# A 5x5 depthwise convolution over pixel patches on four column tiles, with the steps in order of image bands

### What does this kernel compute?

```python
x = a + softmax(q k^T / sqrt(C)) v * Wp          # attention along each image row; B, C, H, W = 8, 128, 64, 64
qkv = einsum('oc,bchw->bohw', w_qkv, x)          # 384 channels = 16 heads x (q, k, v) x 8
dw  = conv5x5(qkv, w_dw, padding 2, groups=384)  # one 5x5 kernel for each channel
agg = grouped 1x1 of dw: w_pw is [48, 8, 8]
ms  = concat(qkv, agg)                           # 32 heads of 8 query, key, value channels
kv  = relu(k)^T [v, 1]                           # summed over all pixels of an image
out = relu(q) kv[:, :8] / (relu(q) kv[:, 8] + eps)
return x + batchnorm(w_proj out)
```

### Which lines change?

The convolution now takes patches of 8 rows by 16 columns. A partition of the staged data holds one pixel of such a patch, the columns in pairs. For each of four column tiles a window of 96 partitions holds the 8 rows by 8 columns around four output columns (partitions 0 to 63) and the two rows below and above (64 to 95). It is put together by 18 DMAs straight from DRAM, 8 of them issued by ScalarE; zeros at the image's border are set once. One plain fp32 matmul of 96x32 weights and 256 columns makes 32 output pixels of a patch, four such matmuls a channel, on the four column tiles. The splits of taps and pixels are gone. The steps of the first stage go through the images' bands of 8 rows in the order band, image; its copy to the stage and its x1 halves are written in the new order of pixels, and its key-value sums stay in PSUM for all images. The aggregated queries are stored by ScalarE in four DMAs a head, in the order that the third stage loads. The key-value product of the second stage uses column tiles as well.

```diff
-BLOCKS = 3 * ROWS
+BR, BC = 8, 16
+BLOCKS = W // BC
+ROW = TILES * D
+RUN = D * 4
+BAND = 2 * SET_TILES * D
+PAIR_ROWS = 2 * BR
+LANES = 4 * PAIR_ROWS + 2 * PAIR_ROWS
...
 def load_taps(sp, args, keep, h, s):
-    for first in range(0, P, QUADRANT):
-        ...
+    sp.dma_start(keep["bands"][s][0:LANES, :], args["bands"][bass.ds(s * HEADS + h, 1), :, :].rearrange("g p t -> (g p) t")).then_inc(keep["taps_loaded"][s], 16)
...
 # phase_a, tile_out
-            copy(stage[...].rearrange("p (g t d) -> p g t d", g=GROUPS, d=D)[:, :, STEP_TILES * jc + t, :],
+            copy(stage[...].rearrange("p (g t d i) -> p g t d i", g=GROUPS, t=BLOCKS, i=UNROLL)[:, :, t, :, jc],
                  src[:, 0:QKV].rearrange("p (g d) -> p g d", d=D))
...
 # phase_a, x1 halves
-                    act.copy(x1_hi[:, jb % 2, :], x1[:, jb, :]).then_inc(x1_hi_done, 1)
+                    act.copy(blocked(x1_hi[:, jb % 2, :]), by_row(x1[:, jb, :])).then_inc(x1_hi_done, 1)
...
 # phase_b
+        window = [sb(f"window{s}", [P, QUADS, TILES * D]) for s in range(KINDS)]
...
+        def load_core(sp, h, s):
+            for g, skip, pairs in ((1, 0, 4), (2, 0, 4), (3, 0, 3), (0, 1, 3)):
+                row = (2 * g - 1 + skip) * PAIR_ROWS
+                sp.dma_start(window[s][half(g, skip * PAIR_ROWS, pairs * PAIR_ROWS), g, :],
+                             raw_rows(raw_dram, h, s, row, 0, [[ROW, pairs * PAIR_ROWS], [1, ROW]])).then_inc(core_loaded[s], 16)
+
+        def load_edges(act, h, s):
+            for g, skip, pairs in ((1, 0, 4), (2, 0, 4), (3, 0, 3), (0, 1, 3)):
+                for side, row, to, frm in ((0, 0, 0, BAND), (1, PAIR_ROWS - 4, BAND, 0)):
+                    act.dma_start(window[s][edge(g, side, 4 * skip, 4 * pairs), g, to:to + ROW - BAND],
+                                  raw_rows(raw_dram, h, s, (2 * g - 1 + skip) * PAIR_ROWS + row, frm,
+                                           [[PAIR_ROWS * ROW, pairs], [ROW, 4], [1, ROW - BAND]])).then_inc(edge_loaded[s], 16)
+
+        def load_sides(sp, h, s):
+            for g, pair, row, to, frm in ((0, 0, P - PAIR_ROWS, RUN, 0), (3, 3, 0, 0, RUN)):
+                runs = window[s][:, g, :].rearrange("p (i t) -> p i t", i=SETS)[:, :, to:to + 3 * RUN]
+                sp.dma_start(runs[half(g, pair * PAIR_ROWS, PAIR_ROWS)],
+                             raw_rows(raw_dram, h, s, row, frm, [[ROW, PAIR_ROWS], [4 * RUN, SETS], [1, 3 * RUN]])).then_inc(side_loaded[s], 16)
+                for side, first, at, move in ((0, 0, 0, BAND), (1, PAIR_ROWS - 4, 2, -BAND)):
+                    sp.dma_start(...)
...
                 for c in range(2):
-                    for m in range(3):
-                        pe.matmul(out, hankel_hi[k][:, c, at], raw_hi[k][:, c, :, tiles], start=m == 0, stop=False)
-                        pe.matmul(out, hankel_hi[k][:, c, at], raw_lo[k][:, c, :, tiles], start=False, stop=False)
-                        mm = pe.matmul(out, hankel_lo[k][:, c, at], raw_hi[k][:, c, :, tiles], start=False, stop=m == 2)
+                    d = 2 * k + c
+                    for g in range(QUADS):
+                        pixels = window[s][0:LANES, g, :].rearrange("p (i c t) -> p i c t", c=D, t=4)[:, :, d, :]
+                        at = d * QUADRANT
+                        mm = pe.matmul(ps_dw[k % 2][g * QUADRANT:(g + 1) * QUADRANT, c, :], bands[s][0:LANES, at:at + QUADRANT],
+                                       pixels, start=True, stop=True)
...
-            def taps_upper(h, s, k): ...      # ScalarE and VectorE splits gone
-            def raw_upper(h, s, k): ...
-            def split_lo(h, s, k): ...
...
+                    if q == CHUNKS - 1:
+                        act.wait_ge(pw_out, chunk + 1)
+                        for i in range(UNROLL):
+                            src = q_agg[i * QUADRANT:(i + 1) * QUADRANT, :, :]
+                            dst = bass.AP(qa_dram[:].tensor, (i * C + h * D) * STEP, [[P, QUADRANT], [UNROLL * C * STEP, SETS], [1, P]])
+                            act.dma_start(dst, src).then_inc(q_stored, 16)
...
 # phase_b, VectorE, what it waits for and writes
                 if s < 2:
-                    dst = dw[s][:, :, pair_of].rearrange("p t c -> p c t")
-                    dve.tensor_copy(dst, ps_dw[k % 2][:]).then_inc(dw_out, 1)
+                    dve.tensor_copy(dw[s][:, :, pair_of, :], ps_dw[k % 2][:].rearrange("p c (i t) -> p i c t", t=SET_TILES)).then_inc(dw_out, 1)
...
+            for s in range(KINDS):
+                dve.memset(window[s][:, 0:2, :], 0.0).then_inc(window_zeroed[s], 1)
...
 # phase_c
-                        hi, lo = qs_hi[:, jp % 4, s, :], qs_lo[:, jp % 4, s, :]
+                        hi, lo = (by_row(half[:, jp % 4, s, :]) if s else half[:, jp % 4, s, :] for half in (qs_hi, qs_lo))
```

More of the change, by code:

```diff
@@ L399, in slot @@
                             rows = slice(g * QUADRANT, (g + 1) * QUADRANT)
-                            mm = pe.matmul(ps_kv[rows, 0:KVQ], k1[:, jk % 2, t, rows], v1[:, jk % 2, t, g, :],
-                                           start=jk == 0 and t == 0, stop=jk == UNROLL - 1 and t == STEP_TILES - 1)
+                            mm = pe.matmul(ps_kv[rows, image * KVQ:(image + 1) * KVQ], k1[:, jk % 2, t, rows], v1[:, jk % 2, t, g, :],
+                                           start=False, stop=False)
                     mm.then_inc(kv_mm, 1)
@@ L404, in slot, with kv_zero @@
                     project(c, jc, 2)
-            for j in range(UNROLL):
-                slot(0, j)
-            with pe.Fori(1, SETS) as it:
-                for j in range(UNROLL):
-                    slot(it, j)
+            def kv_zero(start):
+                for g in range(QUADS):
+                    rows = slice(g * QUADRANT, (g + 1) * QUADRANT)
+                    mm = pe.matmul(ps_kv[rows, 0:B * KVQ], keep["consts"][:, ZERO:ZERO + QUADRANT], keep["consts"][:, 0:B * KVQ],
+                                   start=start, stop=not start)
+                return mm
+            kv_zero(True)
+            for it in range(2):
+                for j in range(UNROLL):
+                    slot(it, j, it)
+            with pe.Fori(1, SETS // 2) as r:
+                for odd in range(2):
+                    for j in range(UNROLL):
+                        slot(2 * r + odd, j, odd)
             for j in range(3):
-                slot(SETS, j)
+                slot(SETS, j, 0)
+            kv_zero(False).then_inc(kv_mm, 1)
         def tile_out(eng, copy, relu, c, ic, jc, t, done):
@@ L422, in tile_out @@
             at = ic % 2 * STAGE
-            copy(stage[:, bass.ds(at, STAGE)].rearrange("p (g t d) -> p g t d", g=GROUPS, d=D)[:, :, STEP_TILES * jc + t, :],
+            copy(stage[:, bass.ds(at, STAGE)].rearrange("p (g t d i) -> p g t d i", g=GROUPS, t=BLOCKS, i=UNROLL)[:, :, t, :, jc],
                  src[:, 0:QKV].rearrange("p (g d) -> p g d", d=D))
@@ L516, in slot @@
                 a = UNROLL * it + j
-                (ib, jb), (ic, jc), (ik, jk) = (back(it, j, lag, UNROLL) for lag in (1, 2, 3))
+                (ib, jb), (ic, jc) = (back(it, j, lag, UNROLL) for lag in (1, 2))
                 b, c = a - 1, a - 2
@@ L615, in phase_b @@
         taps_loaded = keep["taps_loaded"]
+        core_loaded = [sem(f"core_loaded{s}") for s in range(KINDS)]
+        edge_loaded, side_loaded = ([sem(f"{name}_loaded{s}") for s in range(KINDS)] for name in ("edge", "side"))
+        window_zeroed = [sem(f"window_zeroed{s}") for s in range(KINDS)]
         q_stored = sem("q_stored")
[L617 to L620, removed]
+        ones_set = sem("ones_set")
+        pw_ready = sem("pw_ready")
         dw_mm, dw_out = sem("dw_mm"), sem("dw_out")
@@ L637, in mixes, with half, edge @@
             return [(h, *at) for at in places.get((s, k), [])] if within(h, HEADS) else []
+        def half(g, first, n):
+            return slice(first, first + n)
+        def edge(g, side, first, n):
+            at = P // 2 + PAIR_ROWS * side + first
+            return slice(at, at + n)
+        def load_core(sp, h, s):
[3 more added lines that the diff above has]
+                             raw_rows(raw_dram, h, s, row, 0, [[ROW, pairs * PAIR_ROWS], [1, ROW]])).then_inc(core_loaded[s], 16)
@@ new lines, in load_sides @@
+        def load_sides(sp, h, s):
[4 more added lines that the diff above has]
+                for side, first, at, move in ((0, 0, 0, BAND), (1, PAIR_ROWS - 4, 2, -BAND)):
+                    sp.dma_start(runs[edge(g, side, 4 * pair, 4), at:at + SETS - 2, :],
+                                 raw_rows(raw_dram, h, s, row + first, frm + at * 4 * RUN + move,
+                                          [[ROW, 4], [4 * RUN, SETS - 2], [1, 3 * RUN]])).then_inc(side_loaded[s], 16)
@@ L705, in group @@
                     else:
-                        pool.tensor_tensor(pw[s][:], tiles, weights, ALU.mult).then_inc(pw_ready, 1)
+                        product(pw[s]).then_inc(pw_ready, 1)
```

(122 more changed lines are left out.)

239 lines of the change are left out of this document (96 added, 143 removed).

### Where does the old version spend its time?

One profiled execution on the slowest core, in us unless ns is written; L12 is line 12 of the kernel. 1 busy time (PEld: TensorE's weight loads), 2 busy tenths in 40 slices (PEclk: granted clock), 3 DMA queues, 4 the chain that ended last, 5 costly groups with the idle time before them and its releaser, 6 DMA issues. The chain is left out here.

```text
span 1402.0 us, 41556 instructions
## 1 busy us (share of the span) xinstructions
PE 1306.5 (93%) x14567; PEld 1136.4 (81%) x14567; DVE 1214.8 (87%) x2357; ACT 869.8 (62%) x1551; POOL 414.2 (30%) x375
## 2 busy tenths in 40 slices
PE   4999999999995999999999999999999989999998
PEld 3888888888875988999889998899988975666665
DVE  4877877877876999999999999999999967888887
ACT  3666666666654866668666686666866634454544
POOL 3444344444331111011111111101111005666666
PEclk8999999999998999999999999999999999999999
DMA  5466767677678878766777667876678343777774
GB/s 140 145 202 218 223 193 223 195 226 217 196 215 228 186 181 203 186 157 158 185 201 188 158 157 184 201 189 157 158 182 200 94 145 119 212 216 212 214 215 137
DMA packets 266239, 259.94 MB, mean 185 GB/s; under 512 B 13920, under 2 KB 227168, under 8 KB 260064
## 3 DMA queue, kind: packets, MB, share of 16 engines
q1 hardware_dynamic: 266208, 259.54, 67.3%
HBM read 158.82 MB, written 100.66 MB: 185 GB/s over the span
## 5 line engine op out<-in xcount | busy, mean ns | idle before, releaser
L730 PE MATMUL ps_dw<-raw_hi,hankel_hi 128*128 128x256 f32 x1152 | 348.1, 302 | 23.0 <-DVE raw_lo L895 9.6
L732 PE MATMUL ps_dw<-raw_hi,hankel_lo 128*128 128x256 f32 x1152 | 332.1, 288 | 0.0
L731 PE MATMUL ps_dw<-raw_lo,hankel_hi 128*128 128x256 f32 x1152 | 331.7, 288 | 0.0
L730 PEld LDWEIGHTS ps_dw<-raw_hi,hankel_hi 128*128 128x128 f32 x1152 | 220.7, 192 | 32.5 <-issue 32.3
L895 DVE TENSOR_TENSOR raw_lo<-raw_stage,raw_hi 128x256 fp32r<-128x256 f32 x384 | 233.9, 655 | 12.3 <-ACT raw_hi L833 7.4
L833 ACT CAST raw_hi<-raw_stage 128x512 fp32r<-128x512 f32 x192 | 228.1, 1189 | 9.6 <-DMA raw_stage<-raw_qkv 9.6
L731 PEld LDWEIGHTS ps_dw<-raw_lo,hankel_hi 128*128 128x128 f32 x1152 | 220.7, 192 | 0.0
L732 PEld LDWEIGHTS ps_dw<-raw_hi,hankel_lo 128*128 128x128 f32 x1152 | 220.3, 191 | 0.0
L1184 POOL TENSOR_TENSOR q_scaled_lo<-q_scaled,q_scaled_hi 128x512 fp32r<-128x512 f32 x128 | 161.1, 1280 | 130.3 <-ACT q_scaled_hi L1151 130.3
L891 DVE TENSOR_TENSOR hankel_lo<-hankel,hankel_hi 128x768 fp32r<-128x768 f32 x192 | 186.2, 970 | 8.3 <-ACT hankel_hi L828 8.2
L828 ACT CAST hankel_hi<-hankel 128x768 fp32r<-128x768 f32 x192 | 161.1, 840 | 4.4 <-DVE dw_v L965 3.4
(11 more groups left out here) (161 smaller groups left out, 2949.5 us busy)
## 6 DMA issues: line engine op xcount, KB each, us to landing
raw_stage<-raw_qkv SPq DMA_DIRECT2D x48, 1024.0 KB, 8.7
raw_qkv<-raw_stage SPq DMA_DIRECT2D x45, 1024.0 KB, 5.4
hankel<-in_taps SPq DMA_DIRECT2D x96, 292.0 KB, 5.8
hankel<-in_taps SPq DMA_DIRECT2D x96, 290.0 KB, 6.6
x_in<-in_x SPq DMA_DIRECT2D x64, 256.0 KB, 3.1
x_steps<-x SPq DMA_DIRECT2D x64, 256.0 KB, 2.1
q_aggregated<-raw_stage SPq DMA_DIRECT2D x256, 64.0 KB, 2.0
raw_stage<-q_aggregated SPq DMA_DIRECT2D x64, 256.0 KB, 3.4
```

Source lines behind the costliest of these rows:

```text
L730: pe.matmul(out, hankel_hi[k][:, c, at], raw_hi[k][:, c, :, tiles], start=m == 0, stop=False)
L731: pe.matmul(out, hankel_hi[k][:, c, at], raw_lo[k][:, c, :, tiles], start=False, stop=False)
L732: mm = pe.matmul(out, hankel_lo[k][:, c, at], raw_hi[k][:, c, :, tiles], start=False, stop=m == 2)
```

### How fast was the old version?

| | |
|---|---|
| median of 3 runs | 1403.25 us (1401.36 to 1407.21) |
| profiled execution | 1403.78 us, its span 1402.0 us |
| 40-440 us (first stage), busy | PE 373.7, DVE 312.8, ACT 252.4, POOL 159.0 us; DMA share 0.67, 206 GB/s |
| 475-1070 us (second stage), busy | PE 564.3, DVE 582.1, ACT 416.8, POOL 70.1 us; DMA share 0.71, 178 GB/s |
| 1110-1402 us (third stage), busy | PE 278.4, DVE 230.3, ACT 136.7, POOL 161.1 us; DMA share 0.59, 176 GB/s |
| granted TensorE clock in these three | 0.99, 1.00, 0.99 |
| splits in the second stage, whole run | L895 DVE 233.9 us, L891 DVE 186.2, L833 ACT 228.1, L828 ACT 161.1 |
| full-width fp32 matmul of 128 columns, L357, 60-440 us | 456 records, two a matmul, 60.1 us busy: 0.26 us a matmul |
| DVE copy to the stage, L423, 384 elements a partition | 552 ns |
| DVE copy with a strided write, L922, 256 elements | 682 ns (681 ns in 500-1060 us) |

### What did the forecast say?

DMA was to bound the second stage at 29 us a head, taken as 31 with imperfect overlap: 1403 - 176 saved + 26 given back = 1253, leaned up to 1262 us, range 1190 to 1350.

### What happened to the run time?

New time over old: 1.4262, so slower.

The kernel after takes 2000.42 us (median of 4 runs, 1993.17 to 2012.23) against 1402.51 us before (4 runs); the ratio is 1.4262, 95% interval 1.4186 to 1.4339. The profiled execution took 2000.4 us, its span is 1998.6 us.

What follows compares the result with a forecast made beforehand.

Steps and rivals of the forecast that it cites:

- TensorE needs 27 us a head: Second stage: convolution at 0.5 to 0.6 us a channel, about 13 us, and smaller key-value products leave TensorE 27 us a head.
- The way to a slower kernel that I named: Second stage: column tiles don't overlap, 96 matmuls of 0.43 us, 41 us a head, about 1640 us; slower had chance 0.08.
- 42 us a head now: Second stage before the change: about 439 to 1107 us for 16 heads, 42 us each.
- VectorE loses the splits and falls to about 12 us: Second stage: without splits and strided writes VectorE, 98% busy before, needs about 12 us a head.
- DMA becomes the limit: Second stage: loads, not TensorE or VectorE, set the pace; a kind reads about 1.8 MB core, 0.8 edges, 0.28 sides.
- A kind takes 6.4 us for the long rows, a head 29: Second-stage DMA: 6.4 us long rows plus 2 short a kind, 25 us a head, plus 4 for stored queries.
- the gain of 176 us: Second stage: 31 us a head with imperfect overlap, 11 less than before, saved over 16 heads.
- The first stage gives back 16 us of the saving, for the strided copy: First stage: the staged copy written at a stride of four elements shows some 0.25 us of a 7 us step, 16 us.
- The third stage stays: Third stage: its time was taken as unchanged.
- Zeroing and the first, larger load cost 10 us: Before the second stage: zeroing and the first, larger load add 10 us.

### Why was the prediction wrong?

I predicted 1262 us with a range of 1190 to 1350, and gave 0.89 to a faster kernel. It takes 2000 us, 1.43 times as long. The main cause: the DMAs that put the patches' windows together are laid out so that the engines move 137 GB/s where I counted on about 400, and the second stage follows them. It takes 1161 us, with the window loads left out 515, and 698 in the kernel before.

- **"TensorE needs 27 us a head": nearly right.** Four column tiles run abreast. The eight matmuls of two channels take 1.07 us at full clock, 0.53 a channel, and I had said 0.5 to 0.6. With the window loads left out a head takes 30.7 us once the first loads are in, at a clock of 0.88, and TensorE is busy for 27 of them. The way to a slower kernel that I named, tiles that don't overlap, isn't what happened; I had also priced it too low, at 0.43 us a matmul, where my own 0.53 makes 51 us of convolution a head and not 41.
- **"42 us a head now": 43.6.** I let the second stage of the kernel before end at 1107 us; its last convolution matmul starts at 1134.7. That made the saving too small by 26 us, in the other direction from the miss. A count was off as well, with no effect: the 28.1 us of key-value products in the first stage are those of 61 steps, not 57, and 29 ns a matmul stands.
- **"VectorE loses the splits and falls to about 12 us": right.** It was busy 150 us in 1000 us of the second stage, 11 us a head.
- **"DMA becomes the limit", 10 MB a head: right in kind and volume.** 137 MB went through in 1000 us, 10 MB for each 72.6 us.
- **"A kind takes 6.4 us for the long rows, a head 29": the step that failed.** I took 370 to 437 GB/s from a few slices in which the kernel before loaded 8 KB rows into all 128 partitions. The new loads have long rows too (8 KB for the core, the pixels in a window's partitions 0 to 63, and 7 KB for the edges, the rows above and below in 64 to 95), but another form. A head took 72.5 us; at a mean DMA share of 0.66 that is the work of 48 us on 16 engines and idle engines for the rest. (1) An edge load's source begins with a dimension of 4 or 3 pieces, and it runs on as few engines: the DMA share stood at 0.1 to 0.2 for 10 us and more at a time. With the same bytes read as 16 or 12 adjacent rows these stretches went, and the stage took 113 us less. The Trainium skill, DMA: Bandwidth & Descriptors, "Why a DMA increments its semaphore by 16 and not by 1", states the rule: the engines are the largest number up to 16 that divides the outermost sizes of both sides. The traces agree: shares of 0.1 to 0.2 with 4 and 3 pieces, 0.9 with 16 and 12 rows. (2) A core load writes 64 partitions or fewer; its 8 KB packets took 663 ns against 366. In loads of 128 and 96 partitions, half as many, they took 482, and the stage 191 us less. The Trainium skill, SBUF — State Buffer, "Door 1: The DMA port swizzle", says that partitions 0 to 63 reach only 8 of 16 ports; the packet times agree, though no run here shows ports. (3) The edge loads write 12 or 16 partitions each. With (1) and (2) both changed the stage took 864 us, and with the eight edge loads then put into one of 112 partitions 714; no run takes their width apart from their number. Together the form of core and edge loads cost 1161 - 714 = 447 us of the 463 by which the stage got longer.
- **Even with core and edges in wide form the sum did not hold.** At a DMA share of 0.98 the mixture of long rows, 384-byte sides and 512-byte stores moved 227 GB/s. 10.1 MB a head at that rate are 44.6 us, and 43.6 is what a head took before. So no run that moved all these bytes came near the gain of 176 us: the change trades the 27 us of split matmuls for loads of 2.9 MB a kind into the windows, where 1.0 MB of pixels and 1.2 MB of taps came in before. Whether wide sides and stores would bring more is open; an 8 KB packet still took 523 ns there.
- **"The first stage gives back 16 us of the saving, for the strided copy": it gave back 64, mostly for another reason.** With the copy contiguous again it ended 11 us earlier, near my term; runs that leave this stage alone scatter by 9 us, so the size is rough. With TensorE's loop body cut from 8 steps to 4 it ended 52.5 us earlier. The change had doubled the body to address the sums of all images, and the fetch of its instructions stopped TensorE for 3 to 5 us at two places in each turn. I had read the diff's two loops as bookkeeping. The Trainium skill, Runtime: NRT & Kernel Launch, "Instruction fetch mechanics", tells of such stalls at a taken branch whose target is no longer held. Here the instruction queue moved 51 packets in 340 us with the long body and 1 with the short.
- **"The third stage stays": wrong by 38 us.** It reads one half of its moving operand in pairs of 4-byte elements, 64 bytes apart; three matmuls of a step then start 0.43 us apart and not 0.23. Read contiguously they gave back all 38 us.
- **"Zeroing and the first, larger load cost 10 us": it cost 37.** The first convolution starts 48.9 us after the last projection, 12.0 before. The first window's loads are issued 9 us after that projection, the zeroing of the first window included, so some 40 us lie in these loads and what runs beside them. With core and edges in wide loads the gap was 29.0 us, so some 20 of the 37 are their form again; with the narrow edge loads issued by SyncE, behind the core loads, and not by ScalarE, it was 33.0.

A rival that the trace offered fell: ScalarE, which stands 16.5 us a head in the issue of stores while TensorE waits for it. With these stores and the edge loads issued by SyncE the second stage took 1148 us and not 1161, and TensorE's waits went over from ScalarE (299 us in 1000) to the loads (from 208 to 521). With the window loads left out ScalarE issued the four stores in 3.4 us.

### What carries over to other kernels?

Price a DMA by its form, not by its bytes and row length: how many engines its outermost dimensions allow, how many partitions it writes, and into how many loads the bytes are cut. A rate seen in the profile holds for transfers of the same form under the same load. When an engine waits in the issue of DMAs, look at the DMA share before blaming the queue: a mean of 0.66 can be a few full engines with the others idle. And count the steps in a loop body of the busiest engine, as a doubled body can cost more than the work that it adds.

### What did the runs show of the hardware that I had not expected?

- The same bytes and row lengths moved at 137 GB/s or 227 GB/s, by the form of the loads alone: the shape of source and destination, and 18 loads a kind or 9.
- An 8 KB packet took 366 ns into 128 partitions in the kernel before, 663 into 64 or 48, and 778 when all engines were kept busy in that form: more engines at work lengthened each packet.
- An fp32r matmul of 512 columns whose moving operand comes in 8-byte pairs starts 0.43 us after the one before it, a contiguous one 0.23. The fp32 convolution, with runs of 16 bytes, showed no such loss: 0.53 us a channel, as worked out from contiguous ones.
- A loop body of 8 steps on TensorE was fetched again in every turn (0.84 MB in 340 us), one of 4 steps was not.
